# Four-layer graph network on one core: projections placed inside the last layer's graph softmax, and layer norm statistics taken per tile

## The edit

- `rsqrt` does three Newton steps instead of four.
- `normalize` no longer takes statistics; `measure(src, t)` does statistics and aggregation of one tile, with a wait between, and is called where tile t is completed: in `conv`, in `add_out` (unless `last_term` is False: `L2.out`, `L2f.s2`, `L3.gout`), behind `F1.y`, `L1f.hs`, the last expert of layer 2 and the end of layer 3's attention part. Only the first norm of x measures five tiles in a row of its own.
- `conv` does its passes per tile, and scale and gain, and inverse root and bias, are fused into two operations with a pointer scalar (four dependent operations a tile in place of five passes). In layer 3's last norm the same: subtract the mean and multiply by gamma, multiply by the root and add into X; beta is added to X ahead of the output product.
- `add_out` waits for its own addition in every tile, also where nothing is measured.
- Layer 3: TensorE does q ahead of the score spreads, k between them and the maxima's spreads, v behind these. `WEIGHTS` and `TILES` follow. ScalarE copies q, takes exp of q ahead of the maxima's copies, exp of k behind the softmax. GpSimd waits for the scores ahead of its clamps. DVE empties the k tiles and joins q behind the maxima, two v tiles ahead of the multiplications and three behind, and joins k behind the weighting.
- The ten weight tiles: leaky(s + d) - m is the larger of (d - m) + s and (0.2 d - m) + 0.2 s. Two operations a head prepare both rows; ScalarE adds 0.2 s (`L3.low`), and one fused DVE operation adds s and takes the larger. The multiplication clamps at 3.0e38 in the same operation. The ten tiles lie in other buffers.

```
+                pool.wait_ge(*made("L3.sd"))
...
+                pe.wait_ge(*weight_ready("L3_wq"))
+                dense_cols("L3.q", xnT, weight("L3_wq"), KC)
                 pe.wait_ge(*made("L3.sd"))
                 for j in range(4):
                     spread("L3.sdB", j, lambda t: sd[0:R, j, t:t + 1])
+                pe.wait_ge(*weight_ready("L3_wk"))
+                dense_rows("L3.k", [(xnT, weight("L3_wk"))])
                 pe.wait_ge(*made("L3.mx"))
                 for j in range(2):
                     spread("L3.mxB", j, lambda t: mxc[0:R, j, t:t + 1])
+                pe.wait_ge(*weight_ready("L3_wv"))
+                dense_rows("L3.v", [(xnT, weight("L3_wv"))])
                 pe.wait_ge(*made("L3.pt"))
                 pe.wait_ge(*made("L3.onec"))
                 pe.wait_ge(*evacd("L3.xp"))
...
-                qkv("L3")
...
+                act.wait_ge(*made("L3.sd"))
...
+                copy_cols("L3.q", lambda c: qT[:, c, :], KC, ACT.Identity, bias=lambda c: col("L3_mix_bq", c))
                 copy_spread("L3.sdB", 4, lambda j: sB[:, j, :])
+                exp_q("L3")
                 copy_spread("L3.mxB", 2, lambda j: mB[:, j, :])
                 for j in range(10):
+                    act.wait_ge(*made("L3.less", j // 5 + 1))
+                    make(nc.scalar.activation(pT[j], sB[:, j // 5, :], ACT.Identity,
+                                              bias=sdl[0:R, j // 5, j % 5:j % 5 + 1]), "L3.low")
+                for j in range(10):
                     act.wait_ge(*made("L3.sub", j + 1))
-                    make(nc.scalar.activation(pT[:, j, :], pT[:, j, :], ACT.Exp), "L3.pexp")
+                    make(nc.scalar.activation(pT[j], pT[j], ACT.Exp), "L3.pexp")
+                exp_k("L3")
                 copy_turned("L3.gT", colsof(B(3), 2), 2)
-                copy_cols("L3.q", lambda c: qT[:, c, :], KC, ACT.Identity, bias=lambda c: col("L3_mix_bq", c))
-                exps("L3")
                 copy_turned("L3.oT", oT)
...
-                for k in range(4):
+                for k in range(3):
```

The DVE side of it: per tile in the norms, and the softmax:

```
+            def measure(src, t):
+
+                st.done(V.bn_stats(stats[0:R, t, :], src[:, t, :]))
+                st.after()
+                st.done(V.bn_aggr(mv[0:R, t, :], stats[0:R, t, :]))
+
+            def normalize(put):
+
...
+                    dve.wait_ge(*evacd(stage, t))
+                    if i:
                         st.done(V.tensor_tensor(u5[:, t, :], u5[:, t, :], hR[:, t, :], ALU.add))
-                    st.after()
-                dve.wait_ge(*evacd(stage))
+                        st.after()
+                    measure(u5, t)
...
+                    u = u5[:, t, :]
+                    st.done(V.scalar_tensor_tensor(u, u, m, row(f"L0_gnn_g{i}"), ALU.subtract, ALU.mult))
+                    st.after()
+                    st.done(V.scalar_tensor_tensor(u, u, r, row(f"L0_gnn_b{i}"), ALU.mult, ALU.add))
+                    st.after()
+                    st.done(V.tensor_scalar(hR[:, t, :], u, 0.0, slope, ALU.min, ALU.mult))
+                    st.after()
+                    ins = V.scalar_tensor_tensor(hR[:, t, :], u, 0.0, hR[:, t, :], ALU.max, ALU.add)
...
 
                 for h in range(2):
+                    st.after()
                     for t in range(NT):
-                        st.done(V.tensor_tensor_reduce(out=pT[:, 5 * h + t, :],
+                        st.done(V.tensor_tensor_reduce(out=pT[t],
                                                        in0=AH[0:R, t, :], in1=sB[:, h, :], scale=1.0, scalar=-3.0e38,
                                                        op0=ALU.add, op1=ALU.max, accum_out=mxc[0:R, h, t:t + 1]))
                 st.after()
                 st.done(V.tensor_tensor(mxc[0:R, :, :], mxc[0:R, :, :], sd[0:R, 2:4, :], ALU.add))
                 st.after()
                 make(V.scalar_tensor_tensor(mxc[0:R, :, :], mxc[0:R, :, :], 0.2, mxc[0:R, :, :], ALU.mult, ALU.max), "L3.mx")
+                st.done(V.tensor_scalar(sdl[0:R, :, :], sd[0:R, 0:2, :], 0.2, None, ALU.mult))
+
+                def biased_rows(stage, dst, bias, a, b):
+                    for t in range(a, b):
+                        dve.wait_ge(*full(stage, t))
+                        took(V.tensor_tensor(dst[:, t, :], bank(stage, t)[0:R, :], row(bias), ALU.add), stage, t)
+                biased_rows("L3.k", kR, "L3_mix_bk", 0, NT)
+                map_q("L3")
+                st.after()
+                dve.wait_ge(*evacd("L3.mxB"))
                 for h in range(2):
-                    for s in range(NT):
-                        j = 5 * h + s
-                        st.done(V.tensor_scalar(pT[:, j, :], sB[:, 2 + h, :], sd[0:R, h, s:s + 1], None, ALU.add))
+                    make(V.scalar_tensor_tensor(sB[:, h, :], sB[:, 2 + h, :], 0.2, mB[:, h, :], ALU.mult, ALU.subtract),
+                         "L3.less")
+                    st.done(V.tensor_tensor(sB[:, 2 + h, :], sB[:, 2 + h, :], mB[:, h, :], ALU.subtract))
                 st.after()
                 for j in range(10):
-                    st.done(V.scalar_tensor_tensor(pT[:, j, :], pT[:, j, :], 0.2, pT[:, j, :], ALU.mult, ALU.max))
-                st.after()
-                dve.wait_ge(*evacd("L3.mxB"))
-                for j in range(10):
-                    make(V.tensor_tensor(pT[:, j, :], pT[:, j, :], mB[:, j // 5, :], ALU.subtract), "L3.sub")
+                    dve.wait_ge(*made("L3.low", j + 1))
+                    make(V.scalar_tensor_tensor(pT[j], sB[:, 2 + j // 5, :], sd[0:R, j // 5, j % 5:j % 5 + 1], pT[j],
+                                                ALU.add, ALU.max), "L3.sub")
+                biased_rows("L3.v", vR, "L3_mix_bv", 0, 2)
                 for j in range(10):
                     dve.wait_ge(*made("L3.pexp", j + 1))
-                    make(V.tensor_tensor(pT[:, j, :], pT[:, j, :], AC[0:R, j % 5, :], ALU.mult), "L3.pt")
+                    make(V.scalar_tensor_tensor(pT[j], pT[j], 3.0e38, AC[0:R, j % 5, :], ALU.min, ALU.mult), "L3.pt")
+                biased_rows("L3.v", vR, "L3_mix_bv", 2, NT)
                 for t in range(NT):
                     dve.wait_ge(*full("L3.gat", t))
                     o = bank("L3.gat", t)[0:R, 0:258].rearrange("p (h f) -> p h f", h=2)
...
                 def put3(t, m, r):
-                    st.done(V.tensor_scalar(u5[:, t, :], u5[:, t, :], m, r, ALU.subtract, ALU.mult))
-                normalize(u5, put3)
-                st.after()
-                for t in range(NT):
-                    st.done(V.tensor_tensor(u5[:, t, :], u5[:, t, :], row("L3_mix_gamma"), ALU.mult))
-                st.after()
-                for t in range(NT):
-                    st.done(V.tensor_tensor(Xr[:, t, :], Xr[:, t, :], row("L3_mix_beta"), ALU.add))
-                st.after()
-                for t in range(NT):
-                    make(V.tensor_tensor(Xr[:, t, :], Xr[:, t, :], u5[:, t, :], ALU.add), "L3.done")
+                    u = u5[:, t, :]
+                    st.done(V.scalar_tensor_tensor(u, u, m, row("L3_mix_gamma"), ALU.subtract, ALU.mult))
+                    st.after()
+                    make(V.scalar_tensor_tensor(Xr[:, t, :], u, r, Xr[:, t, :], ALU.mult, ALU.add), "L3.done")
+                normalize(put3)
+                for t in range(NT):
+                    dve.wait_ge(*made("L3.done", t + 1))
+                    measure(Xr, t)
```

More of the change, by code:

```diff
@@ L452, in network @@
         mB = B(2)[0:R, 0:2 * N].rearrange("p (j n) -> p j n", j=2)
-        pT = B(6, 3)[0:R, 0:10 * N].rearrange("p (j n) -> p j n", j=10)
+        pT = ([B(3)[0:R, N * j:N * j + N] for j in range(4)] + [B(2)[0:R, 2 * N:3 * N]]
+              + [ah[0:R, N * j:N * j + N] for j in range(5)])
         og = rowsof(B(5), 256)
@@ L1119, in _ @@
                         ins = mm_all(o[0:R, 129 * h:129 * h + 129],
[L1120 removed]
+                                     [(pT[5 * h + s][:, t * R:(t + 1) * R], xp[:, s, h, :]) for s in range(NT)])
                     ins.then_inc(tile_full, 1)
@@ L1531, in conv @@
                         st.done(ins)
-                if i == 2:
-                    st.after()
-                    for t in range(NT):
+                        st.after()
                         st.done(V.tensor_tensor(Xr[:, t, :], Xr[:, t, :], hR[:, t, :], ALU.add))
-                    st.after()
+                normalize(put)
+                st.after()
             def attention(L, eps_op, eps):
@@ L1563, in attention, with add_out @@
                                          den[0:R, t, :].unsqueeze(2).to_broadcast([R, H, 64]), ALU.mult), L + ".num", t)
-            def add_out(stage, bias, done):
+            def add_out(stage, bias, done, last_term=True):
                 for t in range(NT):
@@ L1573, in add_out @@
                         make(ins, done)
+                        dve.wait_ge(*made(done, t + 1))
                     else:
                         st.done(ins)
+                        st.after()
```

(14 more changed lines are left out.)

69 lines of the change are left out of this document (34 added, 35 removed), and 7 rows, old and new, of tables (TILES, WEIGHTS).

## What the kernel has to compute

```
xn = _layernorm(x)
x = x + L0_gnn(xn) + L0_mix(xn);  x = x + L0_ffn(_layernorm(x))
...
xn = _layernorm(x)
x = x + L3_gnn(xn) + L3_mix(xn);  x = x + L3_ffn(_layernorm(x))
```

```
x = relu(xn @ W1 + b1);  x = relu(x @ W2 + b2)
xp = (x @ Wg).reshape(n, 2, 128)
a = leaky_relu(a_src[src] + a_dst[dst], 0.2)       # two numbers a node and head
a = exp(a - segment_max(a, dst)[dst])
out = segment_sum(xp[src] * (a / segment_sum(a, dst)[dst])) + bias_g;  gnn = out @ W3 + b3

q, k, v = xn @ Wq + bq, xn @ Wk + bk, xn @ Wv + bv  # 8 heads
q, k = elu(q) + 1, elu(k) + 1
out = (q @ (k^T v)) / clip(q . sum(k), 1e-6) @ Wo + bo
y = xn + out;  mix = (y - mean) * rsqrt(var + 1e-5) * gamma + beta
```

## Baseline

| | us |
|---|---|
| timed runs, median of 3 (range) | 4932.3 (4931.12 to 4932.89) |
| profiled execution, its own time | 4929.59 |
| its span in the profile | 4927.6 |
| TensorE, DVE, ScalarE, GpSimd busy | 3898.6, 2478.6, 1414.7, 345.7 |
| mean granted TensorE clock | 0.96 of full speed |
| recurrent stage of layer 1 | some 902 to 3637 |
| layer 3's graph and attention part | 4065 to 4320 |
| layer 3's experts | 4347 to the end |

### Profiler output for the unedited kernel

The page is one execution under the profiler, slowest core; times in us unless marked ns, Lnnn a source line. Parts: engine busy times, 40 slices in busy tenths (PEclk is TensorE's granted clock), DMA queues, the critical chain, the costliest instruction groups (busy, mean ns, idle before and its releaser), DMA issues.

```text
span 4927.6 us, 161288 instructions
## 1 busy us (share of the span) xinstructions
PE 3898.6 (79%) x68148; PEld 2504.9 (51%) x68148; DVE 2478.6 (50%) x10718; ACT 1414.7 (29%) x4675; POOL 345.7 (7%) x314
## 2 busy tenths in 40 slices
PE   9878896877777666777777666666679996789998
PEld 7444453555555444555555444444446744545554
DVE  6323216477767555667776556665542535221111
ACT  0010111344444222444444222245531401011111
POOL 0000000000000222000000221012210000100000
PEclk9888998999999999999999999999999998889999
DMA  2000101200000000000000000000003301011111
GB/s 68 26 30 27 41 26 69 103 27 0 0 0 0 1 1 4 1 0 0 0 0 0 1 2 4 0 1 1 1 24 84 73 30 58 34 37 60 60 60 36
DMA packets 46351, 122.19 MB, mean 25 GB/s; under 512 B 24956, under 2 KB 32915, under 8 KB 35657
## 3 DMA queue, kind: packets, MB, share of 16 engines
q1 hardware_dynamic: 36490, 99.00, 5.9%
q0 software_dynamic: 9776, 22.00, 2.3%
HBM read 105.79 MB, written 14.92 MB: 24 GB/s over the span
## 4 chain that ended last, share of the span: by engine, by line
PE 62%; DVE 28%; issue 5%; ACT 4%; POOL 0%; DVEq 0%; ACTq 0%; POOLq 0%
PE PS L655 31%; PE PS L929 25%; DVE ls_turn L1796 11%; DVE ls_act L1801 4%; ACT ls_gate L1258 3%; PE PS L741 2%; DVE ls_pr L1805 2%; DVE ls_parts L1829 2%; DVE ls_parts L1824 1%; DVE ls_parts L1818 1%; PE PS L1026 1%; PE PS L686 1%; PE PS L1076 1%; DVE stats L1432 1%; PE PS L1016 1%
## 5 line engine op out<-in xcount | busy, mean ns | idle before, releaser
L929 PE MATMUL PS<-BUF,ls_parts 128*3 128x256 bf16 x60000 | 1856.8, 273 | 743.6 <-DVE ls_parts L1829 720.1
L929 PEld LDWEIGHTS PS<-BUF,ls_parts 128*3 128x3 bf16 x60000 | 1318.7, 84 | 1279.7 <-DVE ls_parts L1829 1107.1
L1796 DVE STREAM_TRANSPOSE ls_turn<-PS 128x256 f32<-128x256 f32 x1250 | 557.3, 446 | 488.5 <-PE PS L929 466.2
L655 PE MATMUL PS<-ring,BUF 128*125 128x512 f32 (+1 forms) x1440 | 617.8, 588 | 27.6 <-DVE BUF L1569 11.2
L655 PE MATMUL PS<-BUF,ring 128*128 128x512 f32 (+1 forms) x2176 | 594.6, 435 | 2.3 <-ACT BUF L1166 1.4
L1258 ACT ACTIVATE ls_gate<-ls_act 128x8 f32<-128x8 f32 x1250 | 261.6, 209 | 973.8 <-DVE ls_act L1801 970.5
L655 PEld LDWEIGHTS PS<-BUF,ring 128*128 128x128 f32 x2176 | 330.7, 191 | 273.1 <-issue 271.2
L655 PEld LDWEIGHTS PS<-ring,BUF 128*125 128x125 f32 x1440 | 270.5, 190 | 356.8 <-issue 333.2
L1262 ACT ACTIVATE ls_th<-ls_gate 128x2 f32<-128x2 f32 x1250 | 253.8, 203 | 454.9 <-DVE ls_gate L1810 454.9
L1174 ACT ACTIVATE BUF<-PS,cols 128x625 f32<-128x625 f32 x146 | 114.0, 782 | 712.8 <-PE PS L655 709.9
L1805 DVE SCALAR_TENSOR_TENSOR ls_pr<-ls_gate 128x4 f32<-128x4 f32 x1250 | 203.1, 162 | 178.1 <-ACT ls_gate L1258 173.5
(11 more groups left out here) (291 smaller groups left out, 3038.3 us busy)
## 6 DMA issues: line engine op xcount, KB each, us to landing
cell_bias<-BUF SPq DMA_DIRECT2D x5, 2441.4 KB
BUF<-cell_bias POOLq DMA_DIRECT2D x5, 2441.4 KB, 14.9
ring<-in_L_wo SPq DMA_DIRECT2D x11, 1024.0 KB, 4.8
ring<-in_L_wi SPq DMA_DIRECT2D x8, 1024.0 KB, 4.8
ring<-in_L_wg SPq DMA_DIRECT2D x8, 1024.0 KB, 4.8
ring<-in_L_wout SPq DMA_DIRECT2D x8, 1024.0 KB, 4.8
ring<-in_L_w SPq DMA_DIRECT2D x4, 1024.0 KB, 4.8
ring<-in_L_gnn_Wl SPq DMA_DIRECT2D x3, 1024.0 KB, 7.0
```

The source lines that it names most:

```text
L655: ins = nc.tensor.matmul(out, a, b, start=(j == 0), stop=(j == len(terms) - 1))
L929: ins = nc.tensor.matmul(ls_sum[f][32 * q:32 * q + 3, :].rearrange("p (j n) -> p j n", j=4), ls_cut[:, c, 1:6:2], ls_half[:, s, q, c, :, f ...
L1796: V.transpose(ls_turn[:, 8 * f:8 * f + 8, 1:33], ls_sum[f].rearrange("p (g n) -> p g n", g=8)).then_inc(ls_turned[f], 1)
```

## Measured

The kernel now needs 1.5% less time.

The changed kernel takes 4860.65 us (median of 4 runs, 4859.06 to 4861.12) against 4931.93 for the one before (4 runs): ratio 0.9854, 95% interval 0.9839 to 0.9869. Predicted was 4852.8. The time lies in the predicted range, and the change is faster by 71.3 us instead of 79.5. Between the profiled executions the span fell by 69.2 us (4927.6 to 4858.4), so that is what the comparison of the traces has to explain: 10.3 us less than 79.5.

What follows compares the result with a forecast made beforehand. The prediction saw a chain of stages where one engine works while others wait, led by TensorE dense products. Norms 31.6 plus last-layer softmax and order 47.9 gave 79.5 us off the 4932.3 median: 4852.8 us, range 4842 to 4868.

Steps and rivals of the forecast that it cites:

- The norms' prices: Norms outside the graph softmax: 0.6 us less per norm for the Newton step, 2.7 for per-tile statistics behind slow tiles.
- Three norms behind slow tiles: Norms after layer 0's feed-forward, before the recurrence and after layer 2's graph output: 3.3 us each, 9.9 gained.
- convolution 1: From its last full tile to the copies behind the norm: 18.3 us instead of 24.2, gain 5.9.
- the last layer's end: From last output tile full to first normalized tile: 18.4 us instead of 26.4, gain 8.0.
- VectorE's walk through the softmax: Last layer's DVE chain among q, k, v: maxima 17.3 us later, weighting at 4181.4, head products at 4206.5 instead of 4245.20.
- The clamps: GpSimd's five clamps of k beside VectorE's softmax operations: charged 2.5 us, bounds 0 and 7.3.
- Rival 3: Last layer's softmax: each clamp holds DVE for its whole length, 7.3 us instead of 2.5; 4857.6 us, chance 0.08.
- rival 1: Last layer: full clock at the weighting and clamps free, 2.9 + 2.5 us less; 4847.4 us, chance 0.18.
- behind a dense product they should take what layer 2 shows ... 28.1: Last layer's head products to output projection: 28.1 us as in layer 2 instead of 37.3 at clock 0.53.
- Rival 2: Last layer's head products stay at half clock behind a short output product: 9.2 us more, 4862.0 us, chance 0.10.
- convolution 2 with the next norm: Convolution 2 with the output behind it: gain 6.7 us, 7.3 with the next norm's Newton step.
- Rival 4: Recurrent stage, 625 steps: changed program length ahead delays loop instructions; over 0.127 us a step loses all; chance 0.03.

Runs made afterwards that it cites:

- e3: Changed kernel, but GpSimd waits with the five clamps of k until all ten score tiles are weighted: 4853.51 us, 7.1 us faster than the changed kernel.
- e6: Changed kernel with another last-layer order (score spreads, q, maxima spreads, k, v; v evacuated, q mapped and k clamped behind the weighting): 4850.24 us, 10.4 faster.
- e4: Changed kernel, but the ones products of the three linear attentions are 128 columns wide instead of 1: 4855.27 us, 5.4 us faster than the changed kernel.
- e2: Kernel before with only the last layer's softmax and order changed, all norms as before: 4888.63 us, 44.4 us gained against the kernel before.
- e7: Changed kernel with four Newton steps in the inverse square root instead of three: 4869.32 us, 8.7 us slower than the changed kernel.
- e9: Changed kernel with three idle VectorE operations ahead of the norm before layer 0's router: 6.0 us slower than the changed kernel rerun at 4860.59 us.
- e12: The changed kernel itself measured once more, without idle operations, as the measure for the delayed kernels: 4860.59 us.
- e11: Changed kernel with nine idle VectorE operations ahead of the norm before layer 0's router: 11.3 us slower than the changed kernel rerun at 4860.59 us.
- e5: Changed kernel with linear-attention denominators as two columns on the head products, ones products 128 wide and first: 4838.31 us, 22.3 us below the changed kernel.
- e10: Changed kernel with six idle VectorE operations ahead of the norm before layer 0's router: 0.2 us faster than the changed kernel rerun at 4860.59 us.

## Review

### Why the prediction came out as it did

Right, and by the steps that it gave:
- The norms' prices. Three norms behind slow tiles gave 9.6 us for 9.9 predicted, convolution 1 5.9 for 5.9, the last layer's end 7.8 for 8.0. The price per tile, per statistic and per Newton step from the earlier trace rows carries over.
- VectorE's walk through the softmax. From VectorE's first operation behind the last projection ahead of it (4106.43 before, 4091.66 after) to the first head product it took 138.8 us before and 98.7 after: 40.1 gained for the 38.7 that the walk gives. The clamps cost 1.9 us by e3, for 2.5 charged (taken from one case in the earlier trace rows), within the bounds 0 and 7.3. Rival 3 is refuted here, rival 1 in both halves: the clamps were not free, and the granted clock was 0.50 in the weighting's first 5 us:

```profile
4165.00:4170.00 5.00, 4.69 (x22) 4.69 (x23) 2.05 (x4) 0.00 (x0) 0.00 (x0) 0.50 0.09 34
```

Wrong was the step "behind a dense product they should take what layer 2 shows ... 28.1". It measured 33.1, 5.0 of the 10.3 us that are missing. The step took one layer's stretch as a price of the code. It is one of at least three values of the same code: 37.3 with the clock at half from the first product, 33.1 when it falls some 4.5 us into them, 28.5 to 29.0 when it falls later, in the denominators (e3, e6). Rival 2 named this mechanism with its worst case only. e4 shows the one-column products as a part of the cause. The other part is open: in the changed kernel, e2, e7 and e9 to e12 alike the fall comes some 4.4 us behind the first head product, and in e3 and e6, where the weighting ahead of them was at full clock sooner, it comes some 10 us behind it.

The rest of the 10.3 us, each from the two traces: convolution 2 with the next norm gave 5.6 for 7.3 (1.7, of it 1.15 by the memset at L1458); the other norms 0.9, the last layer's end 0.2; code that nobody touched cost about 3.5 net, namely router 2.2, L1.mq and the product behind it 3.4, layer 0's second expert product 1.5, the first stage 1.2, the recurrence's inputs 1.0 and the recurrence 1.4, against some 7 gained in like places. The sum had no term for any of these; that no more than 3.5 was left of them was luck. The walk gave 1.4 more than predicted. These leave 0.4 us.

Rival 4, the recurrent step that changes with the program ahead of it, did not happen to this change (1.4 us in 625 steps). But e11's last loop shows that a step of an untouched loop can change, by 0.11 us in 87 steps, so "against it: the loops' bodies are the same" was no argument.

Not predicted, and worth more than any error in the sum: the walk accepted that VectorE waits 22 us for the spreads behind q. e6 shows that 8 to 10 us were to be had by order alone.

### What to carry to other kernels

Durations of VectorE operations carry from one place to another within some per cent; a stretch of TensorE products with few columns does not, since it comes at one of two clocks, or both. Give such a stretch a range of its own in the sum, from every row at either level, and better remove it: sums that ride as two further columns on a wide product (e5) were worth more than a finer schedule. And a difference under 10 us in a kernel with a long loop says little about the edit, unless the trace shows it at the place of the edit.

### What the runs showed of the hardware

- The granted clock fell from 0.97 in 4192 to 4195 us to 0.50 in 4195 to 4198 us while the profile counts TensorE as busy without a gap, in products of 128 columns and of one in turn.
- Two profiles of the changed kernel show the router at 8.6 us, L1.mq at 6.7 and 6.8, and the last layer from norm to norm at 202.44 and 202.46 us, while the products with ones in the first stage took 7.33 and 8.54 us. But e6, whose code up to the last layer is the same, had the router at 6.8 and started it 2.8 us later. So most of the clock's pattern reproduces, not all of it, and small edits change it. The Trainium skill, "TensorE: Matmul & The Clock Gate", section "What's actually happening", says that the same kernel can have another number of slow products from run to run. The trace agrees for these products with ones and for e6, and shows no such difference in the last layer.
- A tensor-scalar operation on 125x5 numbers was held until the end of GpSimd's memset (1.32 us in the changed kernel, 0.87 in e9, 0.28 in e10, instead of 0.17), while tensor-tensor operations beside the memset took 0.16 to 0.17. The Trainium skill, "SBUF — State Buffer", section "SBUF: two separate sides", has this as an exclusive lock between VectorE and GpSimd, held by whichever operation starts first. The trace agrees on the waiting to the end; by its stamps VectorE's operation had started first in the changed kernel, by 0.37 us, and was held all the same. It does not agree for the clamps: one operation of VectorE beside each took 1.21 us instead of 0.80, where the clamp took 1.9, so it was not held for the clamp's whole length.
- A step of the recurrent stage takes 4.35 us or 4.45 with the same body: 4.45 in e11's last loop (87 steps) and in eight steps of a short loop in e9, 4.35 in every loop of the changed kernel. What sets it is open.
